# Identity products for TensorE in three of its waits: while x lands, at the last pair's first norm and at its transposition

### Which function is being tuned?

```python
x = _layernorm(x + self_attn(x))         # 16 heads of 8, random features: exp(q.proj - max) * exp(-|q|^2/2)
x = _layernorm(x + cross_attn(x, ctx))   # 16 heads of 64, softmax over ctx's 1500 rows of 96
x = _layernorm(x + ffn(x))               # silu(gate) * up, hidden 384, integer weights / 127
```

### What does the change do?

TensorE's program gets a helper that multiplies `ident` by itself (128x128 by 128x128, float32) into the first 128 columns of `acc`'s second bank. Ten such products stand between the wait for `ident` and the wait for x; ten behind the last pair's output product; two behind its transposition. At the start the first writer of that bank comes later with a start flag; at the end the bank's last reader is VectorE's second product with the reciprocals, which `last_norm` counts. No one reads what the new products write.

```diff
@@ -1020,7 +1020,12 @@
             def mm(dst, lhsT, rhs, start=True, stop=True):
                 return pe.matmul(dst, lhsT, rhs, start=start, stop=stop, skip_group_check=True)
 
+            def keep_warm(count):
+                for _ in range(count):
+                    mm(acc[:, 1, 0:128], ident[:], ident[:])
+
             after(pe, "pool", "ident")
+            keep_warm(10)
             pe.wait_ge(x_landed, 32)
             dst = fill("xT")
             for j in PR:
@@ -1397,6 +1402,11 @@
                 last.then_inc(recip_spread, 1)
             for n, what in enumerate(FINAL):
                 output(what, PAIRS - 1, LAST_BASE + n, n)
+                if what == "out":
+                    pe.wait_ge(last_norm, 2)
+                    keep_warm(10)
+                if what == "x2T":
+                    keep_warm(2)
```

### What does the profiler show before the change?

How to read it: one execution, slowest core, us unless ns; L and a number is a source line. 1 busy time by engine, 2 the same in 40 slices (tenths; PEclk the granted TensorE clock), 3 DMA queues, 4 the chain that set the end, 5 groups by cost and what they waited for, 6 DMA issues and landing times.

```text
span 393.2 us, 6396 instructions
## 1 busy us (share of the span) xinstructions
PE 369.8 (94%) x1981; PEld 309.5 (79%) x1981; DVE 283.2 (72%) x462; ACT 226.6 (58%) x315; POOL 110.7 (28%) x164
## 2 busy tenths in 40 slices
PE   2998989799999999999999999999999999999964
PEld 1677868588888888788887888888878888888863
DVE  1688768599679868966898689668986896654422
ACT  1455546665676667635765676357656763577600
POOL 7347270203122430600432306004323060003000
PEclk9999979999999999999999999999999999999997
DMA  7710000100002000200020002000200010001000
GB/s 192 188 51 1 3 0 2 59 2 0 0 3 72 23 1 3 94 2 0 0 83 11 0 1 94 0 0 0 86 8 0 1 35 0 0 2 53 1 2 6
DMA packets 8469, 10.61 MB, mean 27 GB/s; under 512 B 2820, under 2 KB 6460, under 8 KB 8452
## 3 DMA queue, kind: packets, MB, share of 16 engines
q1 hardware_dynamic: 7310, 9.30, 7.8%
q10 hardware_dynamic: 1142, 1.09, 1.0%
HBM read 10.08 MB, written 0.25 MB: 26 GB/s over the span
## 4 chain that ended last, share of the span: by engine, by line
PE 84%; DVE 6%; issue 5%; ACT 2%; DMA 1%; POOL 0%; ACTq 0%; DVEq 0%; POOLq 0%
PE sc L1021 33%; PE acc L1021 31%; PE mx L1021 15%; PE mx L1099 2%; DVE max_part L870 1%; DMA proj_sb<-in_L_attn_proj_dram 1%; DVE x L818 1%; ACT ct_hi L619 1%; DVE phi L768 1%; DVE feat_max L758 1%; DMA q_hi<-max_row 0%; ACT p_full L651 0%; DVE merged L802 0%; DVE p_lo L887 0%; PE acc L1275 0%
## 5 line engine op out<-in xcount | busy, mean ns | idle before, releaser
L651 ACT ACTIVATE p_full<-sc 125x896 f32<-125x896 f32 x96 | 88.3, 920 | 105.4 <-PE sc L1021 105.2
L870 DVE TENSOR_REDUCE max_part<-mx 128x1 f32<-128x500 f32 x168 | 110.3, 674 | 22.5 <-PE mx L1021 19.8
L887 DVE TENSOR_TENSOR p_lo<-p_full,p_hi 125x896 fp32r<-125x896 f32 x96 | 110.6, 1152 | 19.0 <-ACT p_hi L656 17.7
L656 ACT ACTIVATE p_hi<-sc 125x896 fp32r<-125x896 f32 x96 | 87.6, 913 | 0.0
L1021 PE MATMUL acc<-p_hi,cn_hi 125*97 125x448 f32 x192 | 72.7, 379 | 0.0
L1021 PE MATMUL sc<-q_hi,ct_hi 97*125 97x448 f32 x192 | 72.3, 376 | 0.3 <-DMA q_hi<-max_row 0.3
L1021 PE MATMUL sc<-q_hi,ct_lo 96*125 96x448 f32 x192 | 70.6, 368 | 0.0
L1021 PE MATMUL mx<-ct_hi,q_hi 96*128 96x500 f32 x168 | 67.9, 404 | 2.5 <-DVE max_part L870 1.9
L1021 PE MATMUL sc<-q_lo,ct_hi 96*125 96x448 f32 x192 | 70.2, 365 | 0.0
L1021 PE MATMUL acc<-p_hi,cn_lo 125*97 125x448 f32 x192 | 70.1, 365 | 0.0
L1021 PE MATMUL acc<-p_lo,cn_hi 125*97 125x448 f32 x192 | 69.9, 365 | 0.0
(11 more groups left out here) (197 smaller groups left out, 358.7 us busy)
## 6 DMA issues: line engine op xcount, KB each, us to landing
ctx_nat<-in_ctx_dram SPq DMA_DIRECT2D x8, 562.5 KB
rsum_all<-rsum_dram SPq DMA_DIRECT2D x7, 336.0 KB, 3.0
wq_nat<-in_L_xattn_Wq_dram ACTq DMA_DIRECT2D x1, 512.0 KB, 5.8
wo_nat<-in_L_xattn_Wo_dram SPq DMA_DIRECT2D x1, 512.0 KB, 10.2
wk_nat<-in_L_xattn_Wk_dram ACTq DMA_DIRECT2D x1, 384.0 KB, 7.4
wv_nat<-in_L_xattn_Wv_dram SPq DMA_DIRECT2D x1, 384.0 KB, 8.6
x_sb<-in_x_dram SPq DMA_DIRECT2D x2, 112.0 KB
ffn_int<-in_L_ffn_w_gate_dram SPq DMA_DIRECT2D x1, 192.0 KB, 6.7
```

The lines of the kernel that those rows point to most:

```text
L651: act.activation(p_full[t % 2][:].rearrange("k (s q) -> k s q", s=2), sc[t % 2][0:KP, :, 0:QH], ACT.Exp)
L656: act.activation(p_hi[t % 3][:].rearrange("k (s q) -> k s q", s=2), sc[t % 2][0:KP, :, 0:QH], ACT.Exp).then_inc(phi_ready, 1)
L870: dve.tensor_reduce(max_part[:, j, c:c + 1], mx[at % 2][:, 0:KC], AX.X, ALU.max).then_inc(mx_freed, 1)
L887: dve.tensor_tensor(p_lo[t % 3][:], p_full[t % 2][:], p_hi[t % 3][:].bitcast(F32), ALU.subtract).then_inc(plo_ready, 1)
```

### How fast was the old version?

| | |
|---|---|
| timed, median of three | 398.33 us |
| profiled execution, its own time | 395.0 us |
| its span | 393.2 us |
| TensorE busy / mean granted clock | 94% / 0.984 |
| first TensorE instruction | 6.20 us |
| output product ends | 380.88 us |
| last VectorE instruction ends | 391.19 us |

### Did it help?

Change in run time: -1.2%.

The kernel with the change takes 391.54 us (median of six runs, 389.6 to 393.35) against 397.91 us before (six runs). The two medians lie 6.4 us apart, each of only six runs that spread over 4 to 5 us. The ratio on record for these runs is 0.988 with a 95% interval of 0.9842 to 0.9917: 3.3 to 6.3 us of 397.91, about 4.8. The profiled executions differ far less, spans of 391.6 and 393.2 us, so a good part of the gain isn't in this pair; the experiments look for it.

The account below looks back on a forecast made before the run. TensorE's first products and the last pair's output steps were taken as the path setting the end. 398.33 - 0.7 (end) - 1.0 (start) = 396.6 us, set to 396.2 for the earlier runs' spread, range 391.7 to 398.3.

Parts of the forecast that it names:

- the products hold the clock at the end: Last pair's gate and up: ten products before x2's transposition and two behind it keep the clock full, 0.7 us off.
- the forecast 2.4 us: Last pair, before x2's transposition: ten new products take 2.4 us, which just fits into TensorE's 2.52 us idle.
- the price of the end: Last pair's gate and up: tanh waits for the first half only, so a full clock gives back 0.74 us.
- the terms: Setup: transposition, keys' product, proj's transposition, half the queries' product win 0.5 + 1.0 + 0.5 + 0.5 us, less waits and 0.6.
- Ten products at the slow pace: Start, from `ident` at 1.99 us: ten products last about 4.8 us, to 6.8 us.
- x's transposition was put 0.6 us late: Start: the ten products end 0.6 us past 6.20 us, where the transposition of x began.
- The transposition of x, which was to gain 0.5 us: Start: if the pace has risen by then, the transposition of x wins 0.5 us.
- The gain at the loop's first product: Setup's win, less waits on VectorE's copies and the 0.6 us late start: about 1.2 us earlier.
- 1.0 us of it would reach the end: Of the setup's 1.2 us, 1.0 us reaches the loop, as VectorE is nearly as loaded as TensorE there.
- The way to a slower kernel: Start products end late, pace not risen: 0.6 us lost; 0.3 us more at the end, clock falling all the same: 399.2 us.
- a sum of 1.7 us: Whole kernel: 0.7 us at the end and 1.0 us at the start, taken off 398.33 us.

### Why was the prediction right in its direction and mechanism, and too small in its size?

The main cause of the measured 4.8 us (ratio 0.988) is TensorE's clock in two places, raised ahead of x and held at the end. At the end the profiles show up to 1.6 us of it, at the start about 1.5; what the start gave beyond that is open (below). Each place alone gave its share: with the ten products at the start alone the kernel took 394.16 us, with the twelve at the end alone 395.22, against 396.73 before on the same chip; ratios of 0.9947 and 0.9949, whose product, 0.990, lies inside the interval of the whole change when it was measured again (392.87 us against 396.87, ratio 0.9875, 0.9831 to 0.9919). Timed alone the end gave 2.0 us (0.7 to 3.3) and the start 2.1 (0.7 to 3.5). The profiles show the mechanism, and part of the amount:

| execution profiled | time, mean clock | loop begins | loop | output product to last norm |
|---|---|---|---|---|
| before | 395.0, 0.984 | 72.72 | 301.72 | 14.12 |
| before, again | 395.5, 0.991 | 73.28 | 302.33 | 13.39 |
| before, again | 398.0, 0.977 | 73.06 | 303.51 | 14.98 |
| before, again | 397.2, 0.978 | 71.44 | 304.50 | 14.82 |
| the change | 393.4, 0.989 | 71.31 | 302.28 | 13.39 |
| the change, again | 392.9, 0.989 | 70.91 | 302.28 | 13.40 |

(All times in us; "loop" runs from its first scores' product to the transposition of the last sums.) The means differ by 1.5 us where the loop begins, 0.7 in the loop and 0.9 at the end, 3.2 us together.

Point by point:

- That the products hold the clock at the end was right. With them gate and up took 1.57 us at a granted clock of 1.00; before, 2.90 us at 0.50. The ten took the forecast 2.4 us and ended 0.27 us ahead of the transposition.
- Mis-sized was the price of the end, 0.7 us. It was read from one execution, in which the clock fell only as gate began, at about 384.2 us, and was back for down. That is one of three ends that the kernel before has. The two executions nearest its median (398.0 and 397.2 us) had the clock down from before or just after the transposition until the end, with down at 1.62 us instead of 0.91, and took 14.98 and 14.82 us where the change takes 13.4: 1.4 to 1.6 us to be had. In a third kind it didn't fall at all, and nothing is to be had. That the long end is the common one is an estimate: with the end's products alone the mean clock of the timed runs rises from 0.978 to 0.988, about 8 us less at the low level, and only against the two executions with the long end do the profiles differ by so much (8 to 9 us, against 3.5 and 1).
- At the start the terms were about right against the one execution that they were read from. Ten products at the slow pace were put at 4.8 us and took 4.64; x's transposition was put 0.6 us late and was 0.28 late; the clock was up for the keys' product, 1.10 us instead of 2.05. The transposition of x, which was to gain 0.5 us, gained nothing in the first profile (1.06 us) and some in the second (0.72). The gain at the loop's first product was put at 1.2 us and was 1.41 in the first pair, 1.5 in the means.
- Not seen was that x lands at another time in each run. Where the ten products don't stand ahead of it, its transposition began between 4.80 and 6.69 us (eight profiles); with the ten it began at 6.43 to 6.58 us in all three. So ten products hold it back by up to 1.8 us where x is early, for which the sum had 0.6. From that transposition to the loop it is 64.3 to 64.8 us with the ten and 66.3 to 67.4 in the seven other profiles with the same setup: 1.4 to 3.1 us less, for the raised clock above all, though the length of the later low stretch differs between them too; what the late start costs goes off that. With one product at the start, none of this clock and x there at 4.86 us, the loop began at 71.12 us, as early as with the change.
- That 1.0 us of it would reach the end was near for that pair, which kept 0.85 us: TensorE waited 0.36 us for a maximum where it hadn't, and small shifts took the rest. Against the timed runs it was small, though inside their interval: the start alone gave 2.1 us (0.7 to 3.5).
- The way to a slower kernel, that the products at the start end late and raise no clock, did not happen in any of the three profiled executions with ten: in each the keys' product took 1.10 us.
- The forecast was 396.2 us (391.7 to 398.3), from a base of 398.33, the median of three runs; six give 397.91. The measured 391.54 lies 4.7 us under the forecast and 0.2 us under the range; the ratio, 0.988 of the base of 398.33, gives 393.5 us, inside it. As gains, a sum of 1.7 us stands against 4.8 (3.3 to 6.3). The step that missed is that sum: it subtracted what one execution could give from the median of all of them, and so mis-sized its two terms, 0.7 us at the end and 1.0 at the start. The range reached down that far for the spread of the kernel before and not for a mechanism, so that it holds the ratio's figure is luck.

Two things stay open. Five products at the start, over by 4.55 us and with the clock still low for the keys' product (2.05 us), gave 1.8 us (ratio 0.9954, 0.993 to 0.9978), nearly as much as ten; one product gave nothing (1.0014, 0.9984 to 1.0043). So the raised clock at x explains what the profiles of ten show, but not why five nearly match it, and the 2.1 us of the start can't be put down to it whole. The eleven profiles hint at the loop: it took 301.8 to 302.3 us in the four with five or ten products at the start, and 301.7 to 305.1 (mean 303.1) in the seven with one or none. The difference sits at one place near 166 us: in four of those seven a subtraction of VectorE took 2.96 to 3.17 us beside GpSimd's products and TensorE waited 1.32 to 1.53 us for it, and in two of the four the clock fell as well; in the other profiles the subtraction took at most 2.03 us and the wait was 0.38 or 0.39. The timed runs with five products also have a higher mean clock than the kernel before, 0.983 against 0.978 in the middle. Whether the products at the start cause either of these or it is chance was not tried. And four of the twelve timed runs of the change have a mean clock of 0.995 or 0.996 and are about 3 us shorter than the others (389.6 to 390.1 us); no timed run of the kernel before exceeds 0.991, none with the end alone 0.994. At 0.995 the clock is low for some 4 us in all, at 0.989 for 8.6, so in these runs the setup's low stretch of 6 to 7 us is probably mostly missing. None of them was profiled.

### What carries over to other kernels?

Where TensorE waits on a chain of small steps and then has products on the path, products that no one reads can be put into the wait at no cost, as long as they end before the wait does at the pace that the clock has just then: at the start ten took 4.64 us, to about 6.7 us, where x had landed as early as 4.8 us in other runs; at the end they took 2.40 us, inside the wait. Price such a change from several executions: where the clock falls differs between runs of one kernel, and here the end cost 13.4, 14.1 or 15.0 us. The larger piece may lie where the idle gaps are short: seven products in gaps of 0.2 to 0.6 us in the setup, between 43 and 54 us, and none elsewhere, took the kernel from 396.73 to 393.09 us (ratio 0.9924, 0.9894 to 0.9954, about 3.0 us).

### What did the runs show of the hardware?

The clock falls at another point of the work in each execution. After an output product that ended at 380.88, 383.01 and 382.38 us it fell at about 384.2, 384.8 and 385.1 us, once it didn't fall before the last product, all in one and the same kernel. The Trainium skill, "TensorE: Matmul & The Clock Gate", Part 1, section "What's actually happening", says that the gate's rhythm runs on by itself and that the point of the change so depends on where in it the first products land; the traces agree as far as the fall in the same place moves from run to run.

The fall doesn't need one long idle gap. In the setup of the kernel before TensorE was busy for 5.20 of the 6 us from 48 to 54 us, its waits there were 0.46 us and less, and the clock was at 0.50 from about 53 to 60 us; in two other executions of this kernel the low stretch was 3.4 us long. With seven more products in the setup's gaps the clock stayed at 1.00 there, and the way to the loop was 1.3 to 2.7 us shorter than in the profiles with the setup unchanged.

The granted clock in the profile's rows is 1.00 from time zero although the first products run at half the pace: 0.23 us an instruction of 128 columns at the start, 0.12 at the end. At the start of a kernel the durations have to be read.

Inside the loop a subtraction of VectorE with two operands from SBUF took 3.11 us instead of 1.16 beside GpSimd's products, TensorE then waited 1.47 us, the clock fell, and the following output product took 5.36 us. The Trainium skill, "SBUF — State Buffer", section "Terms", says that VectorE and GpSimd contend for one shared pair of ports, which is held for the full instruction while the loser is blocked. The long subtraction agrees with it; no run here took GpSimd's products away to test it.
